# Interleaving two kinds of half-array matmuls in an attention and mixture-of-experts kernel

**Profile.** How to read it: one execution, slowest core, us unless ns; L and a number is a source line. 1 busy time by engine, 2 the same in 40 slices (tenths; PEclk the granted TensorE clock), 3 DMA queues, 4 the chain that set the end, 5 groups by cost and what they waited for, 6 DMA issues and landing times.

```text
span 550.7 us, 9668 instructions
## 1 busy us (share of the span) xinstructions
PE 474.4 (86%) x2975; PEld 173.7 (32%) x2975; DVE 422.0 (77%) x997; ACT 342.2 (62%) x666; POOL 330.1 (60%) x761
## 2 busy tenths in 40 slices
PE   4499999999999999999999999999998624999920
PEld 2132223222332332333233223223222312677720
DVE  5899899988998999899989989998941430345454
ACT  2018878888788878878887887887796111222100
POOL 5965454545384658857885885786375574255540
PEclk9759999999999999999999999999999575999975
DMA  7346546465554564353534334364110002344258
GB/s 207 59 76 116 129 123 111 90 126 111 120 114 98 102 107 91 78 84 43 103 62 58 67 72 88 42 100 59 19 25 5 3 4 59 89 118 144 67 184 303
DMA packets 127915, 50.39 MB, mean 91 GB/s; under 512 B 105850, under 2 KB 120012, under 8 KB 127864
## 3 DMA queue, kind: packets, MB, share of 16 engines
q1 hardware_dynamic: 123064, 44.82, 39.7%
q0 software_dynamic: 3072, 2.52, 1.6%
q10 hardware_dynamic: 1728, 2.43, 1.2%
HBM read 13.64 MB, written 14.78 MB: 52 GB/s over the span
## 4 chain that ended last, share of the span: by engine, by line
PE 67%; DVE 9%; ACT 8%; DMA 5%; issue 5%; POOL 4%; SPq 2%; POOLq 0%; ACTq 0%; DVEq 0%
PE ps L476 20%; PE ps L462 11%; PE ps L451 11%; ACT probs L643 7%; PE ps L578 5%; DVE neg_max L928 5%; PE ps L592 5%; PE ps L520 5%; PE ps L510 3%; POOL dispatched_rows L1252 2%; PE ps L482 1%; PE ps L515 1%; PE ps L524 1%; DMA probs<-expert_rows 1%; DMA x_all<-in_L_attn_x_dram 1%
## 5 line engine op out<-in xcount | busy, mean ns | idle before, releaser
L928 DVE TENSOR_REDUCE neg_max<-ps 128x1 f32<-128x512 f32 x512 | 322.7, 682 | 28.5 <-PE ps L462 26.9
L643 ACT ACTIVATE probs<-ps 128x512 f32<-128x512 f32 x512 | 275.3, 600 | 64.9 <-PE ps L451 64.3
L476 PE MATMUL ps<-probs,va 128*25 128x512 f32 x1024 | 135.6, 602 | 0.1
L451 PE MATMUL ps<-qm,ks 64*128 64x512 bf16 x512 | 121.5, 380 | 9.2 <-ACT probs L643 5.8
L462 PE MATMUL ps<-ks,qs 64*128 64x512 bf16 x512 | 112.3, 397 | 2.9 <-DVE neg_max L928 2.7
L462 PEld LDWEIGHTS ps<-ks,qs 64*128 64x128 bf16 x512 | 28.0, 93 | 158.9 <-DVE neg_max L928 111.3
L1252 POOL DMA_INDIRECT dispatched_rows<-rec,slot x56 | 55.9, 999 | 17.5 <-issue 15.9
L1133 POOL TENSOR_SCALAR qa<-neg_max 128x16 bf16<-128x16 f32 x32 | 8.4, 261 | 81.3 <-DVE neg_max L928 81.3
L1296 POOL DMA_INDIRECT expert_rows<-q,meta x32 | 31.3, 977 | 37.1 <-DVE q L996 31.2
L451 PEld LDWEIGHTS ps<-qm,ks 64*128 64x128 bf16 x512 | 35.6, 95 | 50.2 <-ACT probs L643 38.0
L520 PE MATMUL ps<-yT,rw_s 128*128 128x512 f32 x64 | 37.6, 680 | 0.8 <-ACT yT L677 0.8
(11 more groups left out here) (158 smaller groups left out, 548.8 us busy)
## 6 DMA issues: line engine op xcount, KB each, us to landing
expert_rows<-blank SPq DMA_DIRECT2D x16, 256.0 KB, 2.9
w<-in_L_ffn_ew_dram SPq DMA_DIRECT2D x16, 256.0 KB, 3.2
probs<-expert_rows SPq DMA_DIRECT2D x16, 256.0 KB, 5.6
dispatched_rows<-blank SPq DMA_DIRECT2D x4, 520.0 KB, 3.7
rec_l<-dispatched_rows SPq DMA_DIRECT2D x8, 260.0 KB, 4.1
x_all<-in_L_attn_x_dram SPq DMA_DIRECT2D x8, 256.0 KB, 4.9
out_dram<-probs ACTq DMA_DIRECT2D x8, 256.0 KB, 4.8
dispatched_rows<-rec,slot POOLq DMA_INDIRECT x64, 2.3
```

The source lines that it names most:

```text
L451: pe.matmul(act_bank("exp", G, 2 * j + i), ks[G % 4][head, pair, st * P:(st + 1) * P], qm[G % 2][head, pair, :], start=True, stop=True).th ...
L476: mm = pe.matmul(acc[32 * h:32 * h + VSTEP, :], va[b % 3][:, st, at:at + VSTEP], probs[:, st, h, :], start=(n == 0 and st == 0), stop=(n = ...
L643: act.activation(probs[:, st, 2 * pair + i, :], act_bank("exp", G, 2 * j + i), ACT.Exp, scale=SCALE).then_inc(act_read, 1)
L928: v.tensor_reduce(neg_max[X % 2][:, pair, tt, i, :], dve_bank("plain", X, 2 * u + i), AXIS.X, ALU.max, negate=True).then_inc(dve_read, 1)
```

**Old kernel.**

| | before |
|---|---|
| median of 3 executions | 552.13 us (551.54 to 552.51) |
| profiled execution, its time | 552.51 us |
| its span | 550.7 us |
| TensorE matmul busy | 474.4 us (86%) |
| VectorE busy | 422.0 us (77%) |
| ScalarE busy | 342.2 us (62%) |
| GpSimd busy | 330.1 us (60%) |

**Reference program.**

```python
# attention, on z = layernorm(x)
xw  = einsum('bhtd,hde->bhte', z_heads, w_att_val)
att = softmax(einsum('bhte,bhse->bhts', xw, z_heads) / sqrt(8))
o   = einsum('bhts,bhsd->bhtd', att, (z @ wv_w.T + wv_b) in heads)
x   = x + o @ out_w.T + out_b
# experts, on y = layernorm(x)
logits = relu(y @ rw1 + rb1) @ rw2 + rb2
vals, ids = top_k(logits, 2); probs = softmax(vals)
disp[ids, pos] += y                       # rows of each expert, at most 512
eo = relu(disp @ ew1 + eb1) @ ew2 + eb2
x  = x + sum over the 2 choices of eo[ids, pos] * probs
```

**Patch.** In each step the order in which TensorE issues its four matmuls changes from plain 0, plain 1, score 0, score 1 to score 0, plain 0, score 1, plain 1. The instructions, their waits, their banks and the order within each kind stay the same.

```diff
@@ -550,11 +550,10 @@
                     if (G, j) == (-3, 6):
                         raw_biases()
                     for i in range(2):
+                        if live(G, NG):
+                            score(G, j, i)
                         if live(X, NG):
                             plain(X, u, i)
-                    for i in range(2):
-                        if live(G, NG):
-                            score(G, j, i)
                     if j == 1 and live(G - 1, NG):
                         values(G - 1, TT - 1)
                     elif j % 2 and j > 1 and live(G, NG):
```

**Estimate beforehand.** The prediction took TensorE to bound the attention steps. An added pass of 0.21 us over 256 steps, 54 us at most, minus 18 us absorbed, gave plus 36 us: 588 us, range 570 to 608.

**After the run.** Slower: a run takes 0.51% more time than it did.

The kernel with the change took 553.82 us (median of 13 executions, 552.19 to 555.7) beside 550.59 us for the kernel before (median of 13, 548.29 to 552.58): ratio 1.0051, 95% interval 1.0033 to 1.007. That is 1.8 to 3.9 us slower, not 36 us. The profiled execution took 554.34 us, its span is 552.6 us.

The account below looks back on a forecast made before the run.

Parts of the forecast that it names:

- That TensorE sets the pace of the steps: In the 256 attention steps TensorE was taken to set the pace, busy for 356.62 of 367 us.
- That halves 0 and 1 run side by side: In each step before the change, two matmuls on different row halves overlap: four take 0.54 us, not four times 0.23.
- That matmuls start strictly in the order of issue, so the step has three passes: In each changed step, score 1 waits behind plain 0: three passes of about 0.22 us, not two, plus 0.21 us.
- The price of a pass, 0.21 us in each of 256 steps or 54 us, less some 18 us absorbed: Over the attention steps, the added pass costs 54 us at most; 18 us absorbed leaves plus 36 us.
- That earlier scores win back waits for ScalarE: In the attention steps, ScalarE starts about 0.2 us sooner, taking away 18 of 25 us that scores wait for it.
- The rival named in the prediction: In the attention steps, halves still overlap fully, nothing is added, earlier scores win about 10 us: 542 us; chance of faster 0.06.

**Why the prediction was wrong.**

The prediction was 588 us, 36 us slower; measured was plus 0.51% (0.33 to 0.70), 1.8 to 3.9 us slower. In each step the kernel issues four matmuls: score 0 and plain 0 use half 0 of the array's rows, score 1 and plain 1 half 1. The change put them in the order score 0, plain 0, score 1, plain 1 where both plain matmuls had been ahead.

**The main cause of the measured outcome.** The new order adds no pass, since score 1, issued behind a plain 0 that must wait for half 0 of the array, does not wait with it: it starts on half 1 together with score 0 (207.861 us beside 207.854 in one step; score 1 ahead of plain 0 in 189 of 242 steps, and late for its bank in the others). Both scores run side by side, then both plain matmuls, exactly as before in another sequence. With the interleaving kept and the plain kind put first again the kernel took 551.55 us beside 550.99, ratio 1.0003 (0.9983 to 1.0023): the interleaving as such costs nothing measurable. The half per cent that is left goes with the scores being ahead of the plain matmuls (below).

**That TensorE sets the pace of the steps: right for most of them.** With score 1 held until score 0 had ended, 153 of 256 steps became 0.40 to 0.48 us longer, 65 no longer at all, and the kernel took 621.0 us (one execution), 70 us more where 242 steps of 0.43 us would be 104. So slack would have hidden only part of an added pass, and it does not explain a loss of 1.8 to 3.9 us.

**That halves 0 and 1 run side by side: right.** Two pairs take 0.54 us before the next work, in both kernels.

**That matmuls start strictly in the order of issue, so the step has three passes: wrong.** This is the step that failed, and nothing in the trace before bore on it: there no matmul of a free half was ever issued behind one that waited for the other half. What the runs showed in its place are two passes, as before: 0.54 us from the first of the four matmuls to the next work. The overtaking goes over more than one matmul: with score 0 doubled, score 1 passes two waiting matmuls of half 0 and starts 0.01 us after the first of the step. The page "TensorE: Matmul & The Clock Gate" of the Trainium skill, section "Part 3: Packing small matmuls — row/col tiling", holds that matmuls start and end in program order, and that only weight loads are pulled ahead. The traces here disagree, and so does the time: in strict order each step would have a third pass, and no step of the usual kind grew. The measurement decides. That the program handed to TensorE had another order than the one written is ruled out: in the 53 steps in which score 1 is late, plain 0 starts ahead of it in the order of the change, and with both scores issued ahead of both plain matmuls it starts 0.003 to 0.004 us behind score 1 in 52 of these 53.

**The price of a pass, 0.21 us in each of 256 steps or 54 us, less some 18 us absorbed: right in size, in part by luck.** A kernel in which half 0 does carry one more pass per step (score 0 issued twice) took 589.9 us beside 550.91, plus 39 us where the sum had 36. The sum was applied to a pass that is not there. Its 18 us were put down mainly to the earlier scores, which by themselves won nothing (next paragraph); what hid 15 of the 54 us were steps with slack, 56 of which did not grow at all.

**That earlier scores win back waits for ScalarE: wrong, and the sign of the remainder.** With the scores first but nothing interleaved the kernel took 553.59 us beside 550.99, ratio 1.0038 (1.0017 to 1.006), and 253 of its 256 steps agree with those of the change within 0.02 us. So the half per cent comes from which kind leads. ScalarE does start sooner, but score 1 also asks for its bank sooner, and what it waits is no longer covered by the plain pair running ahead of it; plain 1, issued behind it, is held as well. In seven steps, one in a batch, in which the exponentials run late behind ScalarE's copy of the summed values (0.60 us), this costs 0.14 us each. At two group starts the scores wait for the group's transposed queries with the plain pair behind them, 0.36 and 0.46 us, and at the second the next step gives 0.26 us back. At the first these queries were late because the issue of the transpose ahead of theirs took 2.48 us and not 1.23 as before; why it did is not shown. These two places come to 1.8 us, 1.5 us net, of 2.4 us in all steps past the very first, which itself is 0.5 us shorter. Both places stand at the same size in the trace of the kernel with the scores first and nothing interleaved, and neither in that with the plain kind first, so they go with the lead of the scores and are no accident of one execution. How the 0.9 us between the 1.9 us of the traces and the 2.8 us of the median ratio is made up (1.0051 times 550.59 us) stays open; the interval begins at 1.8 us.

**The rival named in the prediction** (full overlap in the new order, and 10 us won by the earlier scores, 542 us) had the mechanism right and its gain from the earlier scores wrong.

**What to carry to other kernels.**

Where matmuls use disjoint row halves of the array, count passes per half, not in the order of issue: the step lasts as long as the longer of the two queues (0.54 us from its first matmul to the next work with two passes, 0.75 us with three on one half and two on the other), provided that every matmul's semaphore wait is met when it is issued. A wait that is not met does hold everything issued behind it, on either half; so put first the work whose inputs are surely there, and behind it the work that waits for another engine, which it then covers. A change of position in a single step of a loop shifts the spacing of the requests to the other engines and can cost more than the wait it removes: with the plain matmuls first at the group starts alone, two group starts won 0.8 us and 25 others lost 5.5 us.

**What the runs showed of the hardware.**

- TensorE starts a matmul of the free half ahead of one or two matmuls that were issued before it and wait for the other half: 0.007 us after the first matmul of the step past one of them, 0.01 us after it past two (score 0 doubled).
- A semaphore wait is not passed in this way, on either half. With both scores issued ahead of both plain matmuls, a score 1 that is over 0.23 us late for its bank holds plain 0 of the other, free half: it starts 0.003 to 0.004 us behind score 1 in 52 of 53 such steps. Issued ahead of score 1, as in the change, plain 0 starts 0.22 to 0.23 us after score 0 in 49 of these 53.
- A late matmul takes its half's whole queue with it. Doubling score 1 in a kernel that already doubled score 0 cost 0.01 us in 192 steps and 0.21 us in 58 others, in 52 of which plain 1 was late.
- The order in which a timeline merges its rows hides the overtaking. The sign to look for is the length: two scores as "x2" in 0.39 us, with a matmul of another line issued between them, can only have started together.
